# Nodes without links: two passes over their rows made one written-out chain, and Wo Wv as three rounded products

## The diff under test

`settle` and `pass_on` become one stage, `lone_chain`. A step has four slots: attention of quad n, then the layers of quads n-1, n-2 and n-3. x1 and h stay in SBUF between slots, and nothing is loaded again; h of each layer is still stored for `link_layers`. The 224 lookups, the gathers of x and the scatters of the output, four instructions to a quad each, are now on GpSimd in the same step. The attention product by Wo Wv is three products of rounded halves, with the extra halves made by ScalarE (hi) and VectorE (lo). The layers' weights are folded one layer at a time, at the start and after the first two steps. There are no hardware loops in it; indices are read in place of being copied to small tiles. Two small instructions are added to the sorting, and `attend` fills four buffers with zeros by ScalarE.

```diff
+            then(V.tensor_scalar(tail[0:1, :], place[0:1, 0:1], pl.linked[0] * pl.QR - 0.5, None, ALU.is_gt))
+            then(V.tensor_tensor(bad[0:1, 0:1], bad[0:1, 0:1], tail[0:1, :], ALU.add))
...
-                nc.scalar.copy(w["vo"][:, r, :], ps_m[r][:, 0:D]).then_inc(m_ready, 1)
+                nc.scalar.copy(w["vo_hi"][:, r, :], ps_m[r][:, 0:D]).then_inc(m_ready, 1)
...
+            for r in range(C):
+                dve.wait_ge(m_ready, r + 1)
+                V.tensor_tensor(w["vo_lo"][:, r, :], ps_m[r][:, 0:D], w["vo_hi"][:, r, :].bitcast(F32), ALU.subtract)
...
-                if quad.q >= 4:
+                if quad.q < 4:
+                    pool.wait_ge(xo_clear, quad.q + 1)
+                else:
...
+            for j in range(4):
+                nothing = con["ident"][:, :].unsqueeze(1).to_broadcast([P, QT * D // P, P])
+                nc.scalar.activation(xo[j][:].rearrange("p t (a e) -> p (t a) e", e=P), nothing, ACT.Copy, scale=0.0).then_inc(xo_clear, 1)
...
-def settle(nc, pl, con, sgn, x, w, mask_embed, wl, wr, vectors, lw, x1_rows, h_rows):
...
-def pass_on(nc, pl, con, sgn, place_of, lw, h_rows, x1_rows, out):
...
+LAYERS = 3
+XR = 5
+class Slot:
+    def __init__(self, n, k, i):
+        self.n, self.k, self.i, self.q, self.u = n, k, i, n - k, k % 2
+        self.q3, self.q4, self.q5 = self.q % 3, self.q % 4, self.q % XR
+class Chain:
+    def __init__(self, end):
+        self.end, self.steps, self.at, self.row = end, end + LAYERS, {}, []
+        for n in range(self.steps):
+            for k in range(LAYERS + 1):
+                if 0 <= n - k < end:
+                    s = Slot(n, k, len(self.row))
+                    self.at[n, k] = s
+                    self.row.append(s)
+    def turns(self, n):
+        for k in range(LAYERS + 1):
+            yield k, self.at.get((n, k)), self.at.get((n, k + 1) if k < LAYERS else (n + 1, 0))
+    def before(self, s, alike):
+        for i in range(s.i - 1, -1, -1):
+            if alike(self.row[i]):
+                return self.row[i]
+        return None
+def lone_chain(nc, pl, con, sgn, x, w, mask_embed, wl, wr, vectors, lw, place_of, h_rows, out):
...
+        xs, x1 = ([sb(f"{n}{j}", [P, QT, D]) for j in range(XR)] for n in ("x", "x1_"))
+        h = sb("h", [P, QT, D])
+        rows = [[sb(f"rows{k}_{j}", [P, QT, D]) for j in range(3)] for k in range(LAYERS)]
+        z = [sb(f"z{j}", [P, 2, D]) for j in range(2)]
+        hT_hi, hT_lo = ([[sb(f"{n}{u}{j}", [P, 2 * D], F32R) for j in range(2)] for u in range(2)] for n in ("hT_hi", "hT_lo"))
...
+            def store(k, q):
+                if k:
+                    sp.wait_ge(done[k], 2 * q + 2)
+                else:
+                    sp.wait_ge(h2_ready, q + 1)
+                sp.dma_start(quad_places(h_rows[k], (Q0 + q) * pl.QR), rows[k][q % 3][:]).then_inc(stored[k][q % 3], 16)
+            for n in range(chain.steps):
+                for k in (1, 2, 0):
+                    if 0 <= n - k < NB:
+                        store(k, n - k)
...
+            def gather(q):
+                if q >= XR:
+                    pool.wait_ge(done[0], 2 * (q - XR) + 2)
...
+            def scatter(q):
+                pool.wait_ge(done[LAYERS], 2 * q + 2)
...
+            def look(i):
+                for at in range(i * QT, i * QT + QT):
+                    G.indirect_dma_start(
...
+            for n in range(NB + 4):
+                if n < LOOKS:
+                    look(n)
+                if n >= 4:
+                    scatter(n - 4)
+                if n + 4 < NB:
+                    gather(n + 4)
...
+            def bank_free(s, j):
+                past = chain.before(s, lambda o: o.u == s.u)
+                if past is not None:
+                    pe.wait_ge(done[past.k], 2 * past.q + j + 1)
             def dense(s, j):
+                if s.q == 0 and s.k:
+                    pe.wait_ge(lw_ready, s.k)
+                pe.wait_ge(lo_ready, 2 * s.i + j + 1)
+                bank_free(s, j)
+                bank = ps_z[s.u][j]
+                hi, lo = (w["vo_hi"], w["vo_lo"]) if s.k == 0 else (lw[s.k - 1]["hi_s"], lw[s.k - 1]["lo_s"])
+                b = w["bias"][:, 2 * D:4 * D] if s.k == 0 else lw[s.k - 1]["b"][:].rearrange("r t d -> r (t d)")
+                nc.tensor.matmul(bank[:, :], con["ones_r"][:], b, start=True, stop=False)
                 for t in range(2):
                     region = bank[:, t * D:(t + 1) * D]
                     for c in range(C):
                         mine = slice(t * D + c * P, t * D + (c + 1) * P)
+                        nc.tensor.matmul(region, hT_hi[s.u][j][:, mine], hi[:, c, :], start=False, stop=False)
+                        nc.tensor.matmul(region, hT_hi[s.u][j][:, mine], lo[:, c, :], start=False, stop=False)
+                        ins = nc.tensor.matmul(region, hT_lo[s.u][j][:, mine], hi[:, c, :],
                                                start=False, stop=(t == 1 and c == C - 1))
                 ins.then_inc(z_up, 1)
+            for j in range(2):
+                up(chain.row[0], j)
+            for n in range(chain.steps):
+                for k, s, ahead in chain.turns(n):
+                    for j in range(2):
+                        if ahead is not None:
+                            up(ahead, j)
+                        if s is not None:
+                            dense(s, j)
...
+            take_root(0)
+            deviation(0)
+            normalize(0, 0)
+            normalize(0, 1)
+            keep(chain.row[0], 0)
+            keep(chain.row[0], 1)
+            deviation(1)
+            high_halves(0)
+            for n in range(chain.steps):
+                for k, s, ahead in chain.turns(n):
+                    if ahead is not None:
+                        keep(ahead, 0)
+                    if k == 0:
+                        normalize(n + 1, 0)
+                    elif k == 3:
+                        normalize2(n, 1)
+                    if ahead is not None:
+                        keep(ahead, 1)
+                    if k == 1:
+                        normalize(n + 1, 1)
+                        deviation2(n)
+                    elif k == 2:
+                        normalize2(n, 0)
+                    elif k == 3:
+                        deviation(n + 2)
+                if n + 1 < LAYERS:
+                    take_root(n + 1)
+                    high_halves(n + 1)
...
             def close(s, j):
+                k, q, mine = s.k, s.q, slice(2 * j, 2 * j + 2)
+                bank = ps_z[s.u][j][:, :].rearrange("p (t d) -> p t d", t=2)
+                dve.wait_ge(z_up, 2 * s.i + j + 1)
+                if k == 0:
+                    if q >= XR:
+                        dve.wait_ge(out_done[s.q5], 64 * (q // XR))
+                    V.tensor_tensor(x1[s.q5][:, mine, :], xs[s.q5][:, mine, :], bank, ALU.add).then_inc(done[0], 1)
+                    return
+                own = rows[k - 1][s.q3][:, mine, :]
+                if k > 1:
+                    dve.wait_ge(done[k - 1], 2 * q + 2)
+                if k < LAYERS:
+                    if q >= 3:
+                        dve.wait_ge(stored[k][s.q3], 16 * (q // 3))
+                        dve.wait_ge(done[k + 1], 2 * q - 4)
+                    V.scalar_tensor_tensor(out=rows[k][s.q3][:, mine, :], in0=bank, scalar=0.0, in1=own,
+                                           op0=ALU.max, op1=ALU.add).then_inc(done[k], 1)
+                    return
+                if q:
+                    dve.wait_ge(done[k], 2 * q)
+                V.tensor_tensor(z[j][:], bank, own, ALU.add).then_inc(z_half, 1)
+                dve.wait_ge(z_half, 2 * q + j + 1)
+                V.tensor_tensor(x1[s.q5][:, mine, :], z[j][:], x1[s.q5][:, mine, :], ALU.add).then_inc(done[k], 1)
...
+            last = None
+            for n in range(chain.steps):
+                for k, s, ahead in chain.turns(n):
+                    if last is not None:
+                        close(last, 1)
+                    if ahead is not None:
+                        keep_lo(ahead, 0)
+                    if k == 0:
+                        shift(n + 1)
+                    elif k == 1:
+                        statistics2(n)
+                    elif k == 2:
+                        shift2(n)
                     else:
+                        statistics(n + 2)
+                    if ahead is not None:
+                        keep_lo(ahead, 1)
+                    if s is not None:
+                        close(s, 0)
+                    last = s
+                if n + 1 < LAYERS:
+                    fold_weights(n + 1)
+                    low_halves(n + 1)
+            close(last, 1)
...
-        settle(nc, pl, con, signals, x, w, mask_embed, Wl, Wr, vec, lw, x1, hbuf[0])
-        pass_on(nc, pl, con, signals, place_of, lw, hbuf, x1, out)
+        lone_chain(nc, pl, con, signals, x, w, mask_embed, Wl, Wr, vec, lw, place_of, hbuf, out)
```

(295 more changed lines are left out.)

373 lines of the change are left out of this document (32 added, 341 removed).

## The computation

```python
h = jnp.maximum(_layernorm(x, axis=-1), 0.0)
x = x + attention(h, ...) @ Wo.T + bo          # per node, over its links
h = jnp.maximum(_layernorm(x, axis=-1), 0.0)
h = h.at[0].set(mask_embed)
for i in range(3):
    agg = segment_sum(h[src], dst) / deg
    z = agg @ Wl[i] + b[i] + h @ Wr[i]
    z = (z - rmean[i]) * rsqrt(rvar[i] + EPS) * gamma[i] + beta[i]
    z = relu(z) if i != 2 else z
    h = z + h
x = x + h
```

## Baseline

| | us |
|---|---|
| median of 3 runs | 4099.7 (4096.67 to 4100.35) |
| profiled execution, its own time | 4098.1 |
| its span | 4096.5 |
| PE busy | 3114.7 (76%) |
| PEld busy | 2870.4 (70%) |
| DVE busy | 2772.8 (68%) |
| POOL busy | 2345.8 (57%) |
| ACT busy | 1695.2 (41%) |

### Profiler output for the unedited kernel

The page is one execution under the profiler, slowest core; times in us unless marked ns, Lnnn a source line. Parts: engine busy times, 40 slices in busy tenths (PEclk is TensorE's granted clock), DMA queues, the critical chain, the costliest instruction groups (busy, mean ns, idle before and its releaser), DMA issues. The chain is left out here.

```text
span 4096.5 us, 64161 instructions
## 1 busy us (share of the span) xinstructions
PE 3114.7 (76%) x21327; PEld 2870.4 (70%) x21327; DVE 2772.8 (68%) x6213; ACT 1695.2 (41%) x3450; POOL 2345.8 (57%) x2497
## 2 busy tenths in 40 slices
PE   0004788999999937777599999978898799647773
PEld 0003677788888825555599999968898799647663
DVE  8954888888888856666577777755564566445552
ACT  0003455577777737767322222223443344212221
POOL 0146775355555235554277777757773774677773
PEclk9997899999999969999799999989998999878886
DMA  0010122122322235555465666536674765555552
GB/s 10 4 17 26 59 74 70 62 99 91 101 99 91 78 108 192 200 202 193 170 209 209 210 212 211 207 132 200 207 225 154 196 229 176 174 143 171 184 172 68
DMA packets 212330, 576.99 MB, mean 141 GB/s; under 512 B 68105, under 2 KB 73278, under 8 KB 212074
## 3 DMA queue, kind: packets, MB, share of 16 engines
q1 hardware_dynamic: 114922, 356.67, 24.5%
q0 software_dynamic: 97152, 217.09, 18.2%
HBM read 319.35 MB, written 258.67 MB: 141 GB/s over the span
## 5 line engine op out<-in xcount | busy, mean ns | idle before, releaser
L2059 POOL DMA_INDIRECT link_rows<-h_rows,row_at x672 | 718.2, 1069 | 323.6 <-issue 218.4
L2147 ACT ACTIVATE link_mean<-link_sm,inv_deg 128x256 f32<-128x256 f32 x480 | 204.9, 497 | 712.6 <-DVE link_sm L2185 712.6
L1887 ACT CAST pass_hT_hi<-pass_h 128x512 fp32r<-128x512 f32 x348 | 204.6, 588 | 529.4 <-PE pass_h L1848 529.4
L1904 DVE TENSOR_TENSOR pass_hT_lo<-pass_h,pass_hT_hi 128x512 fp32r<-128x512 f32 x348 | 240.2, 690 | 229.9 <-ACT pass_hT_hi L1887 229.7
L1866 PE MATMUL pass_z<-w_hi_s,pass_hT_lo 128*128 128x256 f32 x1392 | 392.7, 282 | 0.0
L1864 PE MATMUL pass_z<-w_hi_s,pass_hT_hi 128*128 128x256 f32 x1392 | 392.5, 282 | 0.0
L1865 PE MATMUL pass_z<-w_lo_s,pass_hT_hi 128*128 128x256 f32 x1392 | 392.5, 282 | 0.0
L2190 DVE TENSOR_TENSOR link_hT_lo<-link_h,link_hT_hi 128x512 fp32r<-128x512 f32 x240 | 165.4, 689 | 312.9 <-ACT link_hT_hi L2156 312.8
L2102 PE MATMUL link_a<-ident,link_mean 128*128 128x128 f32 x960 | 159.4, 293 | 244.5 <-ACT link_mean L2147 244.5
L853 POOL DMA_INDIRECT att_xo<-in_x,node x160 | 166.3, 1040 | 306.5 <-DVE att_x L1218 268.1
L1802 POOL DMA_INDIRECT pass_rid<-node_places,pass_sid x224 | 244.4, 1091 | 101.9 <-issue 55.8
(11 more groups left out here) (404 smaller groups left out, 10756.9 us busy)
## 6 DMA issues: line engine op xcount, KB each, us to landing
link_hs<-h_rows SPq DMA_DIRECT2D x120, 512.0 KB, 4.9
h_rows<-pass_rows SPq DMA_DIRECT2D x116, 512.0 KB, 4.0
h_rows<-link_res SPq DMA_DIRECT2D x80, 512.0 KB, 3.4
x_rows<-lone_x SPq DMA_DIRECT2D x58, 512.0 KB, 2.9
h_rows<-lone_ho SPq DMA_DIRECT2D x58, 512.0 KB, 4.2
pass_rows<-h_rows SPq DMA_DIRECT2D x58, 512.0 KB, 4.4
pass_xs<-x_rows SPq DMA_DIRECT2D x58, 512.0 KB
x_rows<-att_x SPq DMA_DIRECT2D x40, 512.0 KB, 2.9
```

What stands on the lines that cost most here:

```text
L1904: V.tensor_tensor(hT_lo[s.i2][j][:], ps_h[j][:, :], hT_hi[s.i2][j][:].bitcast(F32), ALU.subtract).then_inc(lo_ready, 1)
L2059: G.indirect_dma_start(out=rows[s % RS][:, t, :], out_offset=None, in_=h_rows[q.k][:, :], in_offset=bass.IndirectOffsetOnAxis(ap=con["row_ ...
```

## Measured

The edit saved 5.5% of the run time.

The program takes 3871.8 us (median of 4 runs, 3868.82 to 3873.6) in place of 4098.18 us beside it: a ratio of 0.9449, 95% interval 0.9432 to 0.9465, 226 us less. The profiled execution's span is 3871.2 us; before it was 4096.5 us.

What follows compares the result with a forecast made beforehand. TensorE, VectorE and GpSimd, within 7%, were to bound the joined stage: 998 us of steps plus 75 us of edges, 1,073 in place of 1,286, 213 us less. Forecast 3,887 us, between 3,840 and 3,955 8 times in 10.

Steps and rivals of the forecast that it cites:

- The layers' stage is bound by TensorE, at 4.18 us a slot: Layers' stage before: TensorE at full clock without idle time, 34 matmuls a slot, 4.18 us a slot, 12.5 us a quad.
- The attention stage is a chain of waits, bound by no engine: Attention stage before: PE, DVE and ACT each some 70% busy, 7.8 us a quad in a chain of waits.
- The native products of a quad, 16 records of 416 ns, become 24 short ones: Joined stage's attention slot: despite this replacement, TensorE needs 4 x 4.18 = 16.7 us for four equal slots.
- Three engines within 7% of each other: Joined step: TensorE 16.7, VectorE 15.6, GpSimd 16.1 us, overlapping imperfectly in program order; 17.2 us a step, 998 us.
- Fill, weight folds and drain at 75 us together: Edges of the joined stage: one fill, two weight folds in the first steps and one drain, estimated at 75 us.
- the 213 us forecast: Whole joined stage: 1,073 us in place of 1,286 us for the two old stages, 213 us less.
- The strongest way to a slower time: Joined stage: program order on VectorE and GpSimd serializes slots, step over 21 us; at 21.5, about 4,135 us; slower: chance 0.03.

## Looking back

### Why the prediction was right

The forecast was 3,887 us (3,840 to 3,955); the time is 3,871.8 us, from 4,098.2.

**The main cause.** The attention of the nodes without links ran as a stage of its own at 7.82 us a quad, a round of waits between VectorE and ScalarE in which no engine was over 71% busy (1700 to 1800 us). In the joined stage it is one more slot in a stream that TensorE, 100.00% busy, works through at 4.19 us a slot. So a quad costs 16.75 us in all where it had cost 7.82 + 12.53 = 20.35: 3.6 us less, times 58 is 209 us, and 19 us less at the edges (90 in place of 109, where one filling and draining of the engines stands in place of two) make the 227.7 us that the stage is shorter. That the old stage was bound by that round is shown by one swap in it: with VectorE's shift for the quad two ahead moved ahead of the residual, and nothing else, a quad took 5.96 us and the program 3,993.75 us. The two old stages with that swap come to 5.96 + 12.53 = 18.49 us a quad; joining them, with the halves, takes another 1.74 us off. That the joined stage is bound by TensorE is shown by native products put back in it: VectorE's busy share fell from 89% to 81%, and the step rose to 17.36 us, with TensorE still busy all the time.

The Trainium skill, in "Perfetto Trace Analysis", section "Optimization Strategy", says that where the most contended engine changes over time, interleaving the regimes may help. The trace agrees here: the first stage had no engine at its limit and the second had TensorE busy in 100.00 of 100 us, and joined they take 227.7 us less.

**Point by point.**

- *The layers' stage is bound by TensorE, at 4.18 us a slot, and a fourth slot costs the same.* Right: 16.75 us for four.
- *The attention stage is a chain of waits, bound by no engine.* Right. With the loops alone written out the program took 4,089.6 us, 7 us less; with the halves alone in that stage 4,102.5 us. Neither was its limit.
- *The native products of a quad, 16 records of 416 ns, become 24 short ones, and an attention slot costs TensorE what a layer's slot does.* That was right, but the gain of it is small: with native products in the joined stage the program took 3,898.4 us, so the halves are worth 27 us of the 226, and only there. In the old stage they bought nothing.
- *Three engines within 7% of each other, in program order, will not overlap perfectly; 17.2 us a step.* This term was mis-sized. They do overlap: 16.75 us, TensorE without a gap. 0.45 us x 58 is 26 us that the forecast gave away. The other two stand further below TensorE's 16.7 us than forecast: VectorE is busy for 14.9 us of a step (88.97% of 16.75; 15.6 was forecast), and GpSimd's 12 issues need 12 x 1.30 = 15.6 us (16.1 was forecast, from the 1.09 us of the lookups alone; the gathers of x had taken 1.01 us before, too, and the scatters 1.00). Both wait in every step, VectorE for ScalarE's high halves, GpSimd for the output rows.
- *Fill, weight folds and drain at 75 us together.* Mis-sized the other way: 90 us. In the first 76 us of the stage, to 1550 us, TensorE worked for about 28: its first instruction comes 20 us after the first gather of x (1494.05 us), and each of the two later folds of a layer's weights stops it for some 9 us, because VectorE and ScalarE hand the weights back and forth in their program order between two steps.

Rows of ScalarE, VectorE and TensorE show the second fold, and the last of TensorE the third, from the timeline of after (idle before, and its releaser, in brackets):

```profile
1520.99 0.62 ACT L1589 CAST w_hi_l<-lone_raw_l 128x512 fp32r<-128x512 f32 x1 [6.19 <-DVE lone_b_rows L1723]
...
1524.63 0.75 DVE L1729 TENSOR_TENSOR w_b<-lone_b_rows,lone_b_hi 32x256 fp32r<-32x256 f32 x2 [3.68 <-ACT lone_b_hi L1593]
...
1528.04 0.77 PE L1518 MATMUL lone_z<-w_b,ones_r 128*128 128x512 f32 x1 [8.99 <-DVE lone_hT_lo L1675]
...
1553.01 1.09 PE L1502 MATMUL lone_h<-ident,lone_rows 128*128 128x128 f32 x4 [9.41 <-DVE lone_hT_lo L1675]
```

and the windows around the two folds (length; busy us and instructions of PE, PEld, DVE, ACT, POOL; PEclk; DMA share; GB/s):

```profile
1520.00:1525.00 5.00, 0.00 (x0) 0.00 (x0) 1.27 (x6) 3.97 (x9) 3.09 (x3) 0.92 0.02 0
1525.00:1530.00 5.00, 1.96 (x8) 1.89 (x9) 3.32 (x9) 1.87 (x5) 0.00 (x0) 0.50 0.27 95
...
1545.00:1550.00 5.00, 0.00 (x0) 0.00 (x0) 1.27 (x5) 4.00 (x9) 0.00 (x0) 0.81 0.00 0
1550.00:1555.00 5.00, 2.00 (x9) 1.93 (x10) 3.32 (x9) 1.87 (x5) 0.00 (x0) 0.50 0.00 0
```

ScalarE waits 6.19 us for VectorE's folding, VectorE 3.68 us for the high halves; TensorE does nothing for 8.99 us, and for 9.41 us at the third fold, and in the 5 us in which it starts again its granted clock is 0.50, 1.2 GHz. The two errors, 26 us too much and 15 us too little, partly hid each other, which is luck: by them the joined stage came out 11 us shorter than forecast (1,061.5 us, forecast 1,073). The two stages of before were 3 us longer than the forecast had read (1,289 us between the gathers; 1,286 us between the edges that it took). Together that is the difference between the 213 us forecast and the 228 us measured there. How much of the 90 us a better place for the folds would save was not tried.

- *The strongest way to a slower time: program order on VectorE and GpSimd lines up the slots one after the other, over 21 us a step.* It did not come: 16.75 us.

### What to carry to other kernels

A stage in which no engine is over some 70% busy, as here, can be a round of waits; before joining it to a neighbour, follow one round in the timeline and look for an instruction that stands in program order behind work that it does not need. Here moving one such step won 103 us. Joining the stages won 226, because the work of the waiting stage then cost only its time on TensorE, the neighbour's limit. A cheaper product for TensorE counts only where TensorE is the limit: worth 27 us in the joined stage and nothing in the old one.

### What the runs showed of the hardware beyond that

- A native fp32 product (128x128 by 128x256) is seen as two records, and eight of them took 0.61 us more than the 24 products of rounded halves in their place. At the layers' spacing of about 0.117 us a product (successive starts 2504.76, 2504.88, 2504.99, 2505.11 us in the timeline of after) the 24 are 2.8 us, so a native one is an estimated (2.8 + 0.61) / 8 = 0.43 us, the price of 3.6 rounded ones. The trace of the joined stage with native products agrees: eight records, four products, start at 1702.34 us and the next instruction at 1704.07 us, 0.43 us a product. The Trainium skill ("FP8 and Floating Point Precision", section "TensorE Precision Notes") states four passes for true fp32. Beside the price of a rounded product, the measured 3.6 is a little under four; how many passes a rounded product takes, no run here shows.
- In the profile of a hardware loop a wait can be put down to issue: 100.5 us of idle time ahead of TensorE's weight loads in 300 us were named so, and with the loop written out 97.2 us ahead of the same loads were named as a wait for ScalarE. The loops themselves cost 7 us of 4,097.
